# Two layer norms of a graph network: sums with the additions on VectorE, squares on ScalarE, layer 1 fed a centred x with 1/std in its weights

**Profile.** How to read it: one execution, slowest core, us unless ns; L and a number is a source line. 1 busy time by engine, 2 the same in 40 slices (tenths; PEclk the granted TensorE clock), 3 DMA queues, 4 the chain that set the end, 5 groups by cost and what they waited for, 6 DMA issues and landing times.

```text
span 1200.0 us, 20652 instructions
## 1 busy us (share of the span) xinstructions
PE 1182.4 (99%) x6178; PEld 1006.4 (84%) x6178; DVE 1088.8 (91%) x2981; ACT 703.0 (59%) x1450; POOL 740.4 (62%) x1568
## 2 busy tenths in 40 slices
PE   9999999999999999999999999999999999999995
PEld 8888888888888888888888888888888888888873
DVE  5489999999999999999999999999999999999986
ACT  6556556656556566556556556566556565556553
POOL 2456566566566666666665666665666665656656
PEclk9999999999999999999999999999999999999997
DMA  7112223222222222232232223222222222222111
GB/s 232 60 55 95 81 88 97 89 87 90 80 90 96 88 90 92 76 97 98 80 97 88 73 96 97 84 93 88 78 90 98 88 89 88 82 87 97 56 60 61
DMA packets 58142, 106.51 MB, mean 89 GB/s; under 512 B 6576, under 2 KB 6704, under 8 KB 58032
## 3 DMA queue, kind: packets, MB, share of 16 engines
q1 hardware_dynamic: 58032, 105.21, 26.9%
HBM read 71.63 MB, written 33.55 MB: 88 GB/s over the span
## 4 chain that ended last, share of the span: by engine, by line
PE 94%; POOL 2%; DMA 2%; issue 1%; DVE 1%; ACT 0%; SPq 0%; POOLq 0%; DVEq 0%
PE v_ps L376 29%; PE hu_ps L362 19%; PE s_ps L416 15%; PE hu_ps L366 12%; PE kv_ps L405 7%; PE l_ps L431 7%; PE s_ps L396 2%; PE s_ps L442 1%; PE s_ps L447 1%; DMA xt<-xt_dram 1%; DMA work<-w_grav_dram 1%; POOL rstd L1010 0%; POOL x L1017 0%; PE s_ps L350 0%; POOL rstd L1002 0%
## 5 line engine op out<-in xcount | busy, mean ns | idle before, releaser
L376 PE MATMUL v_ps<-vo_w,ht 128*128 128x512 f32 x1512 | 378.2, 399 | 0.0
L376 PEld LDWEIGHTS v_ps<-vo_w,ht 128*128 128x128 f32 x1512 | 274.7, 188 | 53.6
L362 PE MATMUL hu_ps<-ht,u_hi 128*128 128x512 f32 x1016 | 274.4, 392 | 0.0
L362 PEld LDWEIGHTS hu_ps<-ht,u_hi 128*128 128x128 f32 x1016 | 182.9, 189 | 31.3
L416 PEld LDWEIGHTS s_ps<-hu,ht 128*128 128x128 f32 x1512 | 198.0, 191 | 9.8
L416 PE MATMUL s_ps<-hu,ht 128*128 128x256 f32 x1512 | 201.0, 283 | 0.0
L581 ACT ACTIVATE hu<-hu_ps 128x512 fp32r<-128x512 f32 x248 | 148.0, 597 | 79.1 <-PE hu_ps L366 79.1
L366 PE MATMUL hu_ps<-ht,u_lo 128*128 128x512 f32 x635 | 186.1, 390 | 0.0
L964 POOL TENSOR_SCALAR var_eps<-moments 128x2 f32<-128x2 f32 (+1 forms) x122 | 28.0, 230 | 252.3 <-DVE moments L772 252.3
L680 DVE TENSOR_TENSOR hu<-hu_ps,hu 128x512 fp32r<-128x512 f32 x254 | 170.6, 672 | 3.5 <-ACT hu L557 3.1
L930 POOL TENSOR_TENSOR ht<-xt,ht 128x512 fp32r<-128x512 f32 x128 | 169.7, 1338 | 3.6 <-DVE hu L680 3.6
(11 more groups left out here) (168 smaller groups left out, 2021.3 us busy)
## 6 DMA issues: line engine op xcount, KB each, us to landing
xt<-xt_dram SPq DMA_DIRECT2D x128, 256.0 KB, 3.0
xn<-x_dram SPq DMA_DIRECT2D x128, 256.0 KB, 2.8
out_dram<-rows SPq DMA_DIRECT2D x128, 256.0 KB, 2.0
xt<-w_lang_dram SPq DMA_DIRECT2D x4, 256.0 KB, 3.7
work<-w_grav_dram SPq DMA_DIRECT2D x1, 1024.0 KB, 8.0
xn<-w_v_dram SPq DMA_DIRECT2D x1, 1024.0 KB, 10.2
rows<-w_ot_dram SPq DMA_DIRECT2D x1, 1024.0 KB, 12.4
bias<-bias_dram SPq DMA_DIRECT2D x1, 256.0 KB, 9.7
```

The costliest lines, as they stand in the source:

```text
L362: pe.matmul(ps[:, :], u_hi[:, kind, d, c, :], ht[:, 0, (m // C) % 2, d, :, :], start=(d == 0), stop=False)
L376: mm = pe.matmul(v_bank(m)[:, :], ht[:, a, (m // GROUP) % 2, c, m % GROUP, :], vo_w[:, b, c, :], start=(c == 0 and (a, b) == VALUE_PASSES[0]),
```

**Starting point.**

| what | value |
|---|---|
| time, median of 3 runs (lowest to highest) | 1201.69 us (1201.57 to 1201.79) |
| the profiled execution: time / span | 1201.82 us / 1200.0 us |
| TensorE matmul busy | 1182.4 us, 99% of the span |
| VectorE busy | 1088.8 us, 91% |
| GpSimd busy | 740.4 us, 62% |
| ScalarE busy | 703.0 us, 59% |
| share of TensorE in the chain that ended last | 94% |

**Task.**

```python
# x (128, 128, 512) float32, adj (128, 128); layer 0:
z_l, z_g, v = x @ W_lang.T, x @ W_grav.T, x @ W_V.T
A_l = relu(cosine(z_l, z_l)) * not_eye            # (128, 128) for each graph
A_g = exp(-d2(z_g, z_g) / (2 sigma^2)) * not_eye
K = w_l * rownorm(A_l * adj) + (1 - w_l) * rownorm(A_g * adj)
x = layernorm(x + (K @ v) @ W_O.T)
# layer 1: einsum('bnf,nm->bmf', x, adj * adj) + bias
x = layernorm(x + einsum(x, adj * adj) + bias)
# layernorm(x) = (x - mean) / sqrt(var + 1e-5), over the 512 features
```

**Modification.** For all graphs but the last ones, the sums over the features are taken by VectorE's additions of the residual (`accum_out`), GpSimd turns them into negative means, and ScalarE squares the centred rows with a sum. Layer 1 takes the centred x, not yet divided by its deviation; 1/std is multiplied into a copy of layer 1's weights (`w1s`) for each graph. The statistics instructions and the normalization leave VectorE's loop; the doubling of the low parts of x goes from ScalarE to VectorE. The addition of x moves to the head of VectorE's iteration, the centred low part stands ahead of `k_mix`, and GpSimd makes the low parts of x right behind the norms, one iteration later than before.

```diff
         END = B - GROUP
+        LN1, LN2 = range(END - 2), range(END - 3)
...
             def aggregate(g):
+                weight = w1
                 pe.wait_ge(x1_lo, g + 1)
+                if g < END - 2:
+                    weight = w1s
+                    pe.wait_ge(w1s_lo, g + 1)
                 if g >= 1:
                     pe.wait_ge(res2_set, g)
                 for a, b in PASSES:
-                    mm = pe.matmul(l1_ps[:, :], w1[:, a, :], x1[:, b, g % 2, :],
+                    mm = pe.matmul(l1_ps[:, :], weight[:, a, :], x1[:, b, g % 2, :],
                                    start=(a, b) == PASSES[0], stop=(a, b) == PASSES[-1])
...
-            for q in range(C):
-                double_lo(q)
...
+            def centred_high(g):
+                act.wait_ge(mean1_set, g + 1)
+                act.activation(x1[:, 0, g % 2, :], res1[:, :], ACT.Identity,
+                               bias=neg_mean[:, g % 2, 0:1]).then_inc(x1_hi, 1)
+
+            def square_1(g):
+                if g >= 2:
+                    act.wait_ge(square2_set, g - 1)
+                act.activation(x1f[:, :], res1[:, :], ACT.Square, bias=neg_mean[:, g % 2, 0:1],
+                               accum_out=squares[:, g % 2, 0:1]).then_inc(square1_set, 1)
+
+            def square_2(g):
+                act.wait_ge(mean2_set, g + 1)
+                act.wait_ge(square1_set, g + 2)
+                act.activation(x1f[:, :], res2[:, g % 2, :], ACT.Square, bias=neg_mean[:, (g + 1) % 2, 1:2],
+                               accum_out=squares[:, (g + 1) % 2, 1:2]).then_inc(square2_set, 1)
+
+            def w1s_high(g):
+                act.wait_ge(rstd_set, g + 1)
+                act.activation(w1s[:, 0, :], w1f[:, 1, :], ACT.Copy, scale=rstd[:, g % 2, 0:1]).then_inc(w1s_hi, 1)
 
             def k_mix(g):
                 act.wait_ge(coef_set, g + 1)
...
 
             for m in range(END):
                 p_copy(m)
+                if m - 2 in LN1:
+                    centred_high(m - 2)
                 v_high(m)
+                if m - 2 in LN1:
+                    square_1(m - 2)
                 hu_high(m, 0)
                 lower(m)
                 if m >= 4:
                     y_out(m - 4)
-                for q in twice(m):
-                    double_lo(q)
-                split_next(m, 0)
                 hu_high(m, 1)
                 if m >= 1:
                     kt_high(m - 1)
+                if m - 3 in LN2:
+                    square_2(m - 3)
+                distance_exp(m)
+                split_next(m, 0)
                 split_next(m, 1)
-                distance_exp(m)
+                if m - 2 in LN1:
+                    w1s_high(m - 2)
                 split_next(m, 2)
                 split_next(m, 3)
-                if m >= 2:
-                    x1_high(m - 2)
...
+            for q in range(C):
+                _, (_, lo) = raw_chunk(q)
+                dve.wait_ge(ht_lo, q + 1)
+                dve.tensor_scalar(lo, lo.bitcast(F32), 2.0, None, ALU.mult).then_inc(ht_two, 1)
...
             def add_bias(g):
                 dve.wait_ge(l1_mm, g + 1)
+                if g in LN2:
+                    dve.scalar_tensor_tensor(res2[:, g % 2, :], l1_ps[:, :], 1.0, bias[:, :], ALU.mult, ALU.add,
+                                             accum_out=sums[:, (g + 1) % 2, 1:2]).then_inc(res2_set, 1)
+                    return
                 if g + 3 >= B:
...
             def add_x(g):
                 dve.wait_ge(kv_mm, g + 1)
-                if g >= 1:
-                    dve.wait_ge(x1_set, g)
+                if g - 1 in LN1:
+                    dve.wait_ge(x1_lo, g)
+                    dve.wait_ge(square1_set, g)
+                elif g >= 1:
+                    dve.wait_ge(x1_set, g - END + 2)
                 dve.wait_ge(xn_in[g % GROUP], 16 * (g // GROUP + 1))
+                if g in LN1:
+                    dve.scalar_tensor_tensor(res1[:, :], kv_ps[:, :], 1.0, xn[:, g % GROUP, :], ALU.mult, ALU.add,
+                                             accum_out=sums[:, g % 2, 0:1]).then_inc(res1_set, 1)
+                    return
                 dve.tensor_tensor(res1[:, :], kv_ps[:, :], xn[:, g % GROUP, :], ALU.add).then_inc(res1_set, 1)
+
+            def centred_low(g):
+                dve.wait_ge(x1_hi, g + 1)
+                dve.scalar_tensor_tensor(x1[:, 1, g % 2, :], res1[:, :], neg_mean[:, g % 2, 0:1],
+                                         x1[:, 0, g % 2, :].bitcast(F32), ALU.add, ALU.subtract).then_inc(x1_lo, 1)
+
+            def w1s_low(g):
+                dve.wait_ge(w1s_hi, g + 1)
+                dve.scalar_tensor_tensor(w1s[:, 1, :], w1f[:, 1, :], rstd[:, g % 2, 0:1],
+                                         w1s[:, 0, :].bitcast(F32), ALU.mult, ALU.subtract).then_inc(w1s_lo, 1)
+
+            def double_lo(m):
+                _, (_, lo) = raw_chunk(m)
+                dve.wait_ge(ht_lo, m + 1)
+                dve.tensor_scalar(lo, lo.bitcast(F32), 2.0, None, ALU.mult).then_inc(ht_two, 1)
...
+                if m >= 2:
+                    add_x(m - 2)
                 diagonals(m)
+                if m - 2 in LN1:
+                    centred_low(m - 2)
                 if m >= 1:
                     k_mix(m - 1)
                 v_low(m)
...
                     k_full(m - 1)
                 if m >= 3:
                     add_bias(m - 3)
-                if m >= 2:
-                    mean_1(m - 2)
                 hu_low(m, 0)
-                if m >= 3:
-                    mean_2(m - 3)
+                for q in twice(m):
+                    double_lo(q)
                 norm_row(m)
                 if m >= 1:
                     kt_low(m - 1)
                 l_edges(m)
                 hu_low(m, 1)
-                if m >= 2:
-                    normal_1(m - 2)
                 g_edges(m)
-                if m >= 1:
-                    add_x(m - 1)
-                if m >= 2:
-                    x1_low(m - 2)
-                if m >= 1:
-                    spread_1(m - 1)
-
+                if m - 2 in LN1:
+                    w1s_low(m - 2)
+
+            add_x(END - 2)
+            spread_1(END - 2)
...
+            def negate_mean_1(g):
+                pool.wait_ge(res1_set, g + 1)
+                pool.tensor_scalar(neg_mean[:, g % 2, 0:1], sums[:, g % 2, 0:1], -1.0 / D, None, ALU.mult).then_inc(mean1_set, 1)
+
+            def negate_mean_2(g):
+                p = (g + 1) % 2
+                pool.wait_ge(res2_set, g + 1)
+                pool.tensor_scalar(neg_mean[:, p, 1:2], sums[:, p, 1:2], -1.0 / D, None, ALU.mult).then_inc(mean2_set, 1)
+
             def deviations(m):
                 p = m % 2
-                a, b = (0 if m <= B + 1 else 1), (2 if m >= 3 else 1)
-                pool.wait_ge(ident_set, 1)
-                if m <= B + 1:
-                    pool.wait_ge(moments1, m - 1)
+                a, b = 0, (2 if m >= 3 else 1)
+                pool.wait_ge(square1_set, m - 1)
                 if m >= 3:
-                    pool.wait_ge(moments2, m - 2)
-                pool.tensor_scalar(var_eps[:, p, a:b], moments[:, p, a:b, 1], LN_EPS, None, ALU.add).then_inc(var_set, 1)
+                    pool.wait_ge(square2_set, m - 2)
+                pool.tensor_scalar(var_eps[:, p, a:b], squares[:, p, a:b], 1.0 / D, LN_EPS, ALU.mult, ALU.add).then_inc(var_set, 1)
...
-                pool.tensor_scalar(shift[:, p:p + 1], moments[:, p, 1, 0:1], -1.0, rstd[:, p, 1:2],
-                                   ALU.mult, ALU.mult).then_inc(shift_set, 1)
+                pool.tensor_scalar(shift[:, p:p + 1], neg_mean[:, p, 1:2], rstd[:, p, 1:2], None,
+                                   ALU.mult).then_inc(shift_set, 1)
...
             for m in range(END):
+                if m - 2 in LN1:
+                    negate_mean_1(m - 2)
                 norms(m)
+                if m >= 1:
+                    for q in low_half(m - 1):
+                        split_ht(q)
+                if m - 3 in LN2:
+                    negate_mean_2(m - 3)
                 if m >= 2:
                     deviations(m)
-                for q in low_half(m):
-                    split_ht(q)
                 floors(m)
                 coefs(m)
                 if m >= 3:
```

More of the change, by code:

```diff
@@ L83, in build @@
         w1 = sb("w1", [P, 2, P], F32R)
+        w1s = sb("w1s", [P, 2, P], F32R)
         work = sb("work", [P, C, D])
@@ L110, in build @@
         moments = sb("moments", [P, 2, 2, 2])
+        sums = sb("sums", [P, 2, 2])
+        neg_mean = sb("neg_mean", [P, 2, 2])
+        squares = sb("squares", [P, 2, 2])
         var_eps = sb("var_eps", [P, 2, 2])
@@ L154, in build @@
         turned = sem("turned")
+        mean1_set, mean2_set, square1_set, square2_set = (sem(f"{what}_set") for what in ("mean1", "mean2", "square1", "square2"))
+        w1s_hi, w1s_lo = sem("w1s_hi"), sem("w1s_lo")
```

(20 more changed lines are left out.)

**Outcome.** Run time went up by 2.1%.

| | before | after |
|---|---|---|
| median of the runs | 1201.63 us | 1226.38 us (1226.07 to 1226.70) |
| ratio, 95% interval | | 1.0208 (1.019 to 1.0225) |
| profiled execution: time / span | 1201.82 / 1200.0 us | 1226.58 / 1224.8 us |
| TensorE matmul busy | 1182.4 us, 99% | 1196.0 us, 98% |
| VectorE busy | 1088.8 us, 91% | 895.1 us, 73% |

A forecast was written before the change was run, and what follows sets the result against it. The prediction took TensorE to bound the loop and expected nothing back from the loop and about nothing from start and end; with K in time and ScalarE's additions covered, that summed to no change, 1202 us, range 1199.5 to 1221.

The forecast's parts named there:

- TensorE bounds the loop and gets nothing back from a freer VectorE: Loop, 60 to 1160 us: TensorE's matmuls are busy 1099.98 of 1100 us, so work leaving VectorE gives nothing back.
- ScalarE's centring and its square, 1.2 us ahead of its other copies, are covered: ScalarE's list in the loop: the two put about 1.2 us ahead of its other copies, counted as costing nothing.
- K, behind the centred low part, ends with 1.0 us left: VectorE's K, which TensorE transposes: begins near 603.65, ends near 604.0, with 1.0 us left of 1.7 before its load.
- The rival: GpSimd's low part delays VectorE's K about 0.2 us in three of four graphs: some 18 us, 1220 us; nearly even chance.

**Why the prediction was wrong.**

The forecast was 1202 us, no change, with a range up to 1221; the measured time is 1226.38 us, 2.1% slower.

*TensorE bounds the loop and gets nothing back from a freer VectorE.* Right. VectorE's work between 60 and 1160 us fell from 1029 to 815 us and no time came of it.

*ScalarE's centring and its square, 1.2 us ahead of its other copies, are covered.* This step failed. The size was nearly right: the two put 1.32 us ahead (0.62 and 0.70). But the prediction gave no reason for "covered". In three of four graphs it is so: p_down, the ScalarE copy that TensorE transposes, had 1.2 us to spare before and ends 0.5 us ahead of TensorE's load after. But the centring waits for a mean from GpSimd, and the prediction never followed GpSimd's list into that mean. In every fourth graph GpSimd makes two low parts of x (2.55 us), then needs ScalarE's second square, and ends its list so late that the next graph's mean begins 0.96 us after its sums are ready. ScalarE stands idle for 1.02 us in front of the centring, p_down is 0.77 us late, K another 0.17 us, and four graphs take 36.71 us for 35.86: 0.85 us, 30 times, is 25.5 us, about the whole loss of 24.75.

That late mean, standing in the lists of ScalarE and VectorE ahead of what TensorE waits for, is the main cause, and it was shown from two sides. With K put ahead of the centred low part alone, the kernel took 1224.48 us; with the centring and its square put behind p_down on top of that, the mean came as late as in the changed kernel and the kernel took 1203.38 us, against 1200.92 before. With most of the second low part left out and every order kept, it took 1207.07 against 1201.06.

*K, behind the centred low part, ends with 1.0 us left.* Right in three of four graphs: K ended at 616.84, 0.84 us ahead of its load.

*The rival: a low part right behind the norms holds VectorE off K, in some 90 graphs, 18 us, 1220 us.* The mechanism is real, its place and size were wrong. K took 0.34 us in three of four graphs of the changed kernel: the first small operation of GpSimd's norms (`sq_floor`) took 0.77 us beside the centred low part, where it had taken 0.22 us, and so the low part began only after K (616.88 against 616.50; 0.55 us sooner it would have been ahead of K). K was held in 30 graphs only, those with the late mean, where it began late, and TensorE's wait for it, 0.17 us each time, came on top of p_down's: some 5 us of the loss. That the rival's 1220 us lies near the measured time is luck. Making K first, alone, gave 1224.48 us, but it is no clean price for K, as it also put off a sum that GpSimd's list waits for and made the mean late in 80 graphs for 30. With the mean moved to VectorE, p_down's wait went and K's grew in its place (K took 1.40 us, TensorE waited 0.42 us), and the kernel took 1214.61 us; with K first as well it took 1205.37 us. The two waits lie one behind the other, so neither edit's gain is the gain of both.

One test misled: moving one of the two low parts to the end of the graph ahead, which has none, gave 1233.03 us. There it stood right ahead of the next mean, which was late again, and K was held in 60 graphs for 30.

Still open: the kernel with the centring behind p_down stays 2.46 us above the kernel before, and the one with the mean on VectorE and K first 4.31 us. Their lists of TensorE's waits show nothing that size. The time lies in the rhythm of the loop: four graphs take 35.92 and 35.97 us for 35.86, 30 times 0.06 and 0.11 us. In the second kernel K is still held in every fourth graph and its load is 0.1 us late, which may be part of it; the cause was not tried.

**What to carry to other kernels.**

Where a new operation goes into an engine's in-order list, follow its input back through the whole list of the engine that makes it, and do so for the longest iteration of a period, not the typical one. Put what the bottleneck engine waits for ahead of operations whose input comes from an engine that is late in that iteration. When one wait is taken away and the time comes back only in part, look for the wait that ended just ahead of it before giving up the theory.

**What the runs showed of the hardware.**

K's operation on VectorE has two tensor inputs in SBUF, and it doesn't share time with GpSimd's 128x512 subtraction: 128x128, 0.34 us alone, it took 0.81 us when it began 0.60 us into the subtraction and 1.40 us when it began 0.04 us into it, and each time ended 0.14 to 0.16 us behind it. It goes the other way too: GpSimd's 128x1 `sq_floor` took 0.77 us in place of 0.22 when it began 0.06 us into the centred low part of VectorE (0.75 us), and ended 0.08 us behind it. The Trainium skill, "SBUF — State Buffer", section "Who interferes with whom", says that an instruction of VectorE with two SBUF inputs contends with a GpSimd instruction that reads SBUF, and that whoever comes first makes the other wait for all of it; these traces agree for the operations named. They do not for GpSimd's 128x1 power: in the kernel before, K's operation began 0.25 us into it, at 602.97, and still took 0.34 us.

```profile
602.72 0.56 POOL L950 TENSOR_TENSOR inv_norm<-sq_floor,powers 128x1 f32<-128x1 f32 x1
```

A sum taken along is read by an instruction of its own on both engines. On ScalarE the 128x512 square took 0.71 to 0.73 us and the read of its accumulator 0.18 to 0.21 us, but the read lies partly beside its neighbours: the next copy began 0.70 us after the square, and 0.62 us after the centring, which has no sum. On VectorE the addition with a sum took 0.69 us, as long as the plain addition, its read took 0.08 us, and the next operation began 0.61 us after the addition of layer 1 with the sum as without it.
